# First graph layer's neighbour sum: two column tiles and one pass over the count matrix

## The chip, the cores and the metric

The kernel runs on one core of one Trainium2 chip. The metric is the device time of one execution in microseconds, the median of three runs. A change within 0.2% (26 us) is called the same time here.

## The reference

Four layers of a graph network run one after another over 6,250 nodes of 64 features and 200,000 edges. The change acts in the second of them (`_L1_gnn_ref`), which adds to each node the normalized rows of its edges' sources:

```python
h = jnp.maximum(_layernorm(x, axis=-1), 0.0)
x = x + segment_sum(h[src], dst, num_segments=6250)      # the layer that changes
```

## The kernel before

The nodes are padded to 49 blocks of 128. An earlier stage scatters the edges into a matrix of counts in DRAM, float32, one row for each source and one column for each destination, so that the layer's sum is a dense product: the 64 features of a block of sources are the stationary operand, and the counts stream past them. The result would need 6,272 float32 columns, and PSUM holds 4,096 in a partition, so `dense_sum` goes over the sources twice: first for destination blocks 0 to 24 (3,200 columns), then for 25 to 48 (3,072 columns). Each block of counts comes by one DMA into a ring of three buffers; TensorE gives a buffer free after its last product, and the next load waits for that. After each pass VectorE copies the sum from PSUM, TensorE transposes it by blocks into a small PSUM tile, eight at a time, and VectorE adds those to x; the second pass's products begin only behind this. Nothing else is computed while the stage runs; `channel_layer`, at the end of the program, reads the same matrix by code of its own.

Of the kernel before, what the change touches and what calls it, by code (L numbers as in the profile page):

```python
# [13 lines left out]
N, E, D, HEADS, RELS = 6250, 200000, 64, 4, 24  # L14
P = 128
NB = 50
NBU = 49
# [18 lines left out]
NU = NBU * P  # L36
# [90 lines left out]
class Net:  # L127
# [7 lines left out]
    def sem(self, name, keep=False):  # L135
        self.made += 1
        made = self.nc.alloc_semaphore(f"{name}_{self.made}")
        if not keep:
            self.stage.append(made)
        return made  # L140
# [1306 lines left out]

def dense_sum(net, tag, source, wide, target, add):  # L1450

    nc = net.nc
    RING = 3
    halves = ((0, 25), (25, NBU))
    most = 25 * P
    with Mem(nc, tag) as t:
        cnt = [t.sb(f"cnt{r}", [P, most]) for r in range(RING)]
        turn = t.sb("turn", [wide, most])
        ps = t.ps("ps", [wide, most])
        tp = t.ps("tp", [P, 512])  # L1460
        some = 512 // wide
        count_rows = net.count_d[0:NU * LD].rearrange("(b p c) -> b p c", p=P, c=LD)
        sem = lambda name: net.sem_again("dense_" + name)
        loaded = [sem(f"loaded{r}") for r in range(RING)]
        cnt_free, summed, moved, turned, taken = (sem(x) for x in ("cnt_free", "summed", "moved", "turned", "taken"))
        with nc.Block() as block:

            @block.sync
            def _(sp):
                sp.sem_inc(cnt_free, RING)  # L1470
                n = 0
                for b0, b1 in halves:
                    for b in range(NBU):
                        sp.wait_ge(cnt_free, 1).then_inc(cnt_free, -1)
                        sp.dma_start(cnt[n % RING][:, 0:(b1 - b0) * P], count_rows[b, :, b0 * P:b1 * P]
                                     ).then_inc(loaded[n % RING], 16)
                        n += 1
                sp.wait_ge(cnt_free, RING).then_inc(cnt_free, -RING)

            @block.tensor  # L1480
            def _(pe):
                n = 0
                for b0, b1 in halves:
                    cols = (b1 - b0) * P
                    for b in range(NBU):
                        pe.wait_ge(loaded[n % RING], 16).then_inc(loaded[n % RING], -16)  # L1486
                        for c in range(0, cols, 512):
                            ins = pe.matmul(ps[:, c:min(c + 512, cols)], source(b),  # L1488
                                            cnt[n % RING][:, c:min(c + 512, cols)], start=b == 0, stop=b == NBU - 1)
                        if b < NBU - 1:  # L1490
                            ins.then_inc(cnt_free, 1)
                        else:
                            ins.then_inc(summed, 1)
                        n += 1
                    pe.wait_ge(moved, 1).then_inc(moved, -1)
                    pe.sem_inc(cnt_free, 1)
                    for i, k0 in enumerate(range(0, b1 - b0, some)):
                        if i:
                            pe.wait_ge(taken, 1).then_inc(taken, -1)
                        for k in range(k0, min(k0 + some, b1 - b0)):  # L1500
                            ins = pe.transpose(tp[:, (k - k0) * wide:(k - k0 + 1) * wide],
                                               turn[:, k * P:(k + 1) * P], net.ident[0:wide, 0:wide])
                        ins.then_inc(turned, 1)
                    pe.wait_ge(taken, 1).then_inc(taken, -1)

            @block.vector
            def _(v):
                for b0, b1 in halves:
                    cols = (b1 - b0) * P
                    v.wait_ge(summed, 1).then_inc(summed, -1)  # L1510
                    v.tensor_copy(turn[:, 0:cols], ps[:, 0:cols]).then_inc(moved, 1)
                    for k0 in range(0, b1 - b0, some):
                        k1 = min(k0 + some, b1 - b0)
                        v.wait_ge(turned, 1).then_inc(turned, -1)
                        here = target[:, b0 + k0:b0 + k1, 0:wide]
                        got = tp[:, 0:(k1 - k0) * wide].rearrange("p (k w) -> p k w", w=wide)
                        if add:
                            v.tensor_tensor(here, here, got, ALU.add).then_inc(taken, 1)
                        else:
                            v.tensor_copy(here, got).then_inc(taken, 1)  # L1520

def gather_sum(net, tag, table, index, acc, cols, ones=False):
# [473 lines left out]
def build(nc, a, out):  # L2000
    net = Net(nc, a)
    net.out = out
    dram = lambda name, shape: nc.dram_tensor(name, shape, F32).ap()
    net.src_d = nc.dram_tensor("src_d", [WL * P], I16).ap()
    net.low_d = nc.dram_tensor("low_d", [WL * P], BF16).ap()
    net.loc_d = nc.dram_tensor("loc_d", [WL * P], BF16).ap()
    net.h0_d = dram("h0_d", [NPAD, D])
    net.count_d = dram("count_d", [NU * LD + EP])
    net.rows_d = dram("rows_d", [EP + G * P, ROW])
    net.weight_d = dram("weight_d", [EP, HEADS])  # L2010
    rel_d = [dram(f"rel{i}_d", [NPAD, RELS * D]) for i in range(2)]
    net.spare_d = dram("spare_d", [2, P, 1])
    with nc.allow_non_contiguous_dma("columns of the edge rows, once"), Mem(nc, "all", "right") as m:
        make_constants(net, m)
        first_norm(net)
        with Mem(nc, "edge") as e:
            net.start_src = e.sb("start_src", [P, NB])
            net.first = e.sb("first", [P, NBU])
            with Mem(nc, "lists") as lists:
                index_lists(net, e, lists)  # L2020
                histogram_src(net, e)
            dst_items(net, m, e)
            source_items(net, m, e)
            node_products(net, e)
            net.retire()
            edge_pass(net, e)
        counts = Mem(nc, "counts", "right")
        counts.__enter__()
        net.aidx, net.aval = counts.sb("aidx", [P, T], U32), counts.sb("aval", [P, T])
        net.list_idx = [counts.sb(f"list_idx{i}", [P, LIST], U32) for i in TWO]  # L2030
        net.list_val = [counts.sb(f"list_val{i}", [P, LIST]) for i in TWO]
        net.placed, net.listed, net.lists_done = ([net.sem(f"count_placed{i}", True) for i in TWO],
                                                 net.sem("count_listed", True), 0)
        edge_softmax(net, m)
        net.retire()
        with Mem(nc, "net") as t:
            net.x = t.sb("x", [P, NB, D])
            acc = t.sb("acc", [P, NB * P])
            bias = t.sb("bias", [P, D])
            net.norm, net.rdeg, net.root, net.isqrt = (t.sb(x, [P, NB]) for x in ("norm", "rdeg", "root", "isqrt"))  # L2040
            attention_sum(net, acc)
            with Mem(nc, "l1") as n:
                norm = Norm(net, n)
                after_attention(net, acc, bias, norm)
                dense_sum(net, "l1s", lambda b: norm.blocks[:, b, :], D, net.x, True)
            counts.__exit__(None, None, None)
            with Mem(nc, "l2") as n:
                norm = Norm(net, n)
                norm_of_x(net, norm)
                for i in range(2):  # L2050
                    relation_table(net, f"l2t{i}", norm.blocks, a[f"W{i + 1}"], rel_d[i])
                    gather_sum(net, f"l2s{i}", rel_d[i].rearrange("n (r f) -> (n r) f", f=D), net.grel, acc, D, i == 0)
                    if i == 0:
                        degrees(net, acc)
                    relation_mean(net, f"l2m{i}", acc, norm.blocks, i == 1)
            own = t.sb("own", [P, NB, 3 * D])
            table = t.sb("table", [P, NB, 2 * D])
            norm = Norm(net, t)
            norm_of_x(net, norm)
            channel_layer(net, norm, acc, own, table)  # L2060
# [33 lines left out]
```

## Time and profile before

| what | value |
|---|---|
| median of three runs | 13068.79 us (13058.13 to 13070.67) |
| profiled execution's own time | 13075.33 us |
| its span in the trace | 13073.8 us |
| mean granted TensorE clock, whole span | 0.711 |
| stage's first load issued, last VectorE add begun | 7417.6 us, 7962.9 us |
| loads of the stage | 49 of 1600 KB and 49 of 1536 KB |
| load, issue to landing, min / median / max | 5.9 / 6.2 / 13.2 us |

```text
span 13073.8 us, 143452 instructions
## 1 busy us (share of the span) xinstructions
PE 7279.5 (56%) x29057; PEld 4941.3 (38%) x29057; DVE 6568.5 (50%) x9555; ACT 2672.6 (20%) x5123; POOL 8128.1 (62%) x8196
## 2 busy tenths in 40 slices
PE   5577777777777772045550298333333633333398
PEld 4344444444444441045550033333333333333343
DVE  6588888888898884789990002111111211111112
ACT  0255555555555552011110001000000100000000
POOL 0377777777777772877777500777777377777600
PEclk9888888888888886556665699555555755555598
DMA  1355555555555558056650285111111311111176
GB/s 21 87 153 155 153 152 155 155 152 153 155 155 153 153 155 58 10 175 195 195 182 0 101 293 218 26 26 26 26 26 26 134 26 26 26 26 26 23 257 230
DMA packets 1019328, 1460.43 MB, mean 112 GB/s; under 512 B 500478, under 2 KB 715998, under 8 KB 994001
## 3 DMA queue, kind: packets, MB, share of 16 engines
q1 hardware_dynamic: 634050, 1074.26, 26.8%
q0 software_dynamic: 284800, 382.51, 11.2%
q10 hardware_dynamic: 100368, 2.41, 0.9%
q8 instruction: 43, 0.70, 0.0%
q14 instruction: 67, 0.55, 0.0%
HBM read 946.06 MB, written 512.36 MB: 112 GB/s over the span
## 5 line engine op out<-in xcount | busy, mean ns | idle before, releaser
L1572 POOL DMA_INDIRECT l2s_got<-rel_d,all_grel x3232 | 3076.9, 952 | 1895.6 <-issue 863.8
L1589 PE MATMUL l2s_ps<-l2s_got,l2s_oh 128*128 128x65 f32 (+1 forms) x6464 | 1469.6, 420 | 2579.6 <-DMA l2s_got<-rel_d,all_grel 2579.6
L1589 PEld LDWEIGHTS l2s_ps<-l2s_got,l2s_oh 128*128 128x128 f32 x6464 | 1405.8, 330 | 2644.2 <-issue 2644.2
L883 PE MATMUL edge_z<-edge_w,edge_feats 128*128 128x512 f32 x3232 | 2007.6, 707 | 582.5 <-PEq L880 568.3
L1610 DVE TENSOR_TENSOR l2s_oh<-l2s_iota,all_dloc 128x1024 f32<-128x1024 f32 x404 | 494.5, 1224 | 3528.5 <-DVEq L1615 3528.1
L803 POOL DMA_INDIRECT rows_d<-edge_rows,edge_place x1624 | 1704.3, 1049 | 703.5 <-issue 487.7
L1284 POOL DMA_INDIRECT count_d<-counts_list_val,counts_list_idx x1568 | 1655.9, 1056 | 503.2 <-issue 464.2
L795 POOL DMA_INDIRECT edge_gath<-h_d,edge_idx x1624 | 1617.2, 996 | 494.9 <-issue 494.6
L1388 PE MATMUL at_ps<-at_msg,at_oh 128*128 128x128 f32 x3520 | 736.8, 394 | 676.5 <-PEq L1384 676.5
L886 PE MATMUL edge_z<-edge_products,edge_oh_dstT 128*128 x3232 | 1102.2, 427 | 0.0
L886 PEld LDWEIGHTS edge_z<-edge_products,edge_oh_dstT 128*128 128x128 f32 x3232 | 703.4, 218 | 954.3 <-issue 954.3
L838 ACT ACTIVATE edge_soft<-edge_z 128x1024 f32<-128x1024 f32 x808 | 828.1, 1025 | 1141.8 <-ACTq L849 1136.8
L989 DVE TENSOR_REDUCE edge_dots<-edge_prod 128x16 f32<-128x1024 f32 x808 | 974.5, 1206 | 0.0
L1388 PEld LDWEIGHTS at_ps<-at_msg,at_oh 128*128 128x128 f32 x3520 | 681.7, 297 | 731.4 <-issue 731.4
L883 PEld LDWEIGHTS edge_z<-edge_w,edge_feats 128*128 128x128 f32 x3232 | 650.5, 224 | 720.4 <-issue 653.0
L898 PE MATMUL edge_at<-edge_upto,edge_oh_loT 128*128 128x50 f32 x3232 | 653.3, 284 | 445.3 <-PEq L897 445.3
L844 ACT ACTIVATE edge_soft<-edge_soft 128x1024 f32<-128x1024 f32 x808 | 855.0, 1058 | 30.8
L1488 PE MATMUL l1s_ps<-l1s_cnt,l_h 128*64 128x512 f32 (+1 forms) x1274 | 519.1, 570 | 574.7 <-PEq L1486 574.7
L971 DVE SCALAR_TENSOR_TENSOR edge_rows<-edge_soft,edge_z 128x512 f32<-128x512 f32 x808 | 549.4, 680 | 489.0 <-DVEq L968 489.0
L898 PEld LDWEIGHTS edge_at<-edge_upto,edge_oh_loT 128*128 128x128 f32 x3232 | 498.7, 195 | 667.7 <-issue 590.5
L974 DVE SCALAR_TENSOR_TENSOR edge_prod<-edge_soft,edge_z 128x512 f32<-128x512 f32 x808 | 547.2, 677 | 0.0
L983 DVE TENSOR_TENSOR edge_prod<-edge_rows,edge_att_ps 128x512 f32<-128x512 f32 x808 | 546.9, 677 | 0.0
(391 smaller groups left out, 8658.4 us busy)
## 6 DMA issues: line engine op xcount, KB each, us to landing
at_rows<-rows_d SPq DMA_DIRECT2D x444, 528.0 KB
count_d<-edge_zero SPq DMA_DIRECT2D x202, 994.0 KB
l1s_cnt<-count_d SPq DMA_DIRECT2D x49, 1600.0 KB, 6.3
ch_cnt<-count_d SPq DMA_DIRECT2D x49, 1600.0 KB, 6.4
rel_d<-l2t_out SPq DMA_DIRECT2D x100, 768.0 KB, 3.3
l1s_cnt<-count_d SPq DMA_DIRECT2D x49, 1536.0 KB, 6.0
ch_cnt<-count_d SPq DMA_DIRECT2D x49, 1536.0 KB, 6.0
edge_drow<-loc_d SPq DMA_DIRECT2D x203, 256.0 KB
```

The lines of the kernel that those rows point to most:

```text
L795: pool.indirect_dma_start(out=gath[q][:, j * D:(j + 1) * D], out_offset=None, in_=net.h0_d, in_offset=bass.IndirectOffsetOnAxis(ap=idx[q][ ...
L803: pool.indirect_dma_start(out=net.rows_d, out_offset=bass.IndirectOffsetOnAxis(ap=place[q][:, j:j + 1], axis=0), in_=rows[q][:, j, :], in_ ...
L838: s.activation(soft, z, ACT.Exp).then_inc(exp_made, 1)
L844: s.activation(soft, soft, ACT.Ln, bias=1.0).then_inc(ready, 1)
L883: pe.matmul(z[p % 2][:, t, :], feats[q][:, j * P:(j + 1) * P], w[:, :], start=True, stop=False, skip_group_check=True)
L886: ins = pe.matmul(z[p % 2][:, t, OUTJ:WIDE], oh_dstT[q][:, j * P:(j + 1) * P], products[:, bass.ds(blocks[j], OUTJ)], start=False, stop=Tr ...
L898: ins = pe.matmul(at_hi[:, j, :], oh_loT[q][:, j * P:(j + 1) * P], upto[j % 2][:, :], start=False, stop=True, skip_group_check=True)
L989: v.tensor_reduce(dots[:, tiles, :].rearrange("p t h -> p (t h)"), prod[:, :, :].rearrange("p t (h d) -> p (t h) d", d=D), AX.X, ALU.add). ...
L1284: pool.indirect_dma_start(out=cells, out_offset=bass.IndirectOffsetOnAxis(ap=net.list_idx[i][:, k:k + 1], axis=0), in_=net.list_val[i][:, ...
L1388: ins = pe.matmul(ps[q][:, j, :], oh[q][:, n, :], msg[q][:, n, :], start=k == 0, stop=k == SPAN - 1)
L1572: pool.indirect_dma_start(out=got[k % RING][:, j, 0:cols], out_offset=None, in_=table, in_offset=bass.IndirectOffsetOnAxis(ap=index[:, w:w ...
L1589: ins = pe.matmul(ps_flat[:, bass.ds(blocks[j], wide)], oh[q][:, j, :], got[r][:, j, 0:wide], start=False, stop=True, skip_group_check=True)
```

## The change

`dense_sum` gives way to `first_sum`, which goes over the sources once. A load brings a block's whole row of counts (128 x 6,272 float32, 3,136 KB), again into a ring of three buffers. The lower 25 destination blocks are summed in PSUM partitions 0 to 63 and the upper 24 in partitions 64 to 127, by products that alternate between the two halves, each with the same 128x64 stationary operand. At the end two copies move 64x128 and 128x3072 values, and 25 transposes, four at a time, feed two additions per group, one for the upper blocks and one for the lower.

```diff
-    halves = ((0, 25), (25, NBU))
+    HALF = 25
+    LOW, HIGH = HALF * P, (NBU - HALF) * P
...
-        cnt = [t.sb(f"cnt{r}", [P, most]) for r in range(RING)]
-        turn = t.sb("turn", [wide, most])
-        ps = t.ps("ps", [wide, most])
-        tp = t.ps("tp", [P, 512])
+        cnt = [t.sb(f"cnt{r}", [P, NU]) for r in range(RING)]
+        turn = t.sb("turn", [P, LOW])
+        ps = t.ps("ps", [P, LOW])
+        tp = t.ps("tp", [P, 4, P])
...
+                for b in range(NBU):
+                    r = b % RING
+                    sp.wait_ge(cnt_free, 1).then_inc(cnt_free, -1)
+                    sp.dma_start(cnt[r][:, :], count_rows[b, :, 0:NU]).then_inc(loaded[r], 16)
...
+                for b in range(NBU):
+                    r = b % RING
+                    pe.wait_ge(loaded[r], 16).then_inc(loaded[r], -16)
+                    for c in range(0, LOW, 512):
+                        for half, wide in ((0, LOW), (1, HIGH)):
+                            c1 = min(c + 512, wide)
+                            ins = pe.matmul(ps[half * D:(half + 1) * D, c:c1], norm.blocks[:, b, :],
+                                            cnt[r][:, half * LOW + c:half * LOW + c1], start=b == 0,
+                                            stop=b == NBU - 1, skip_group_check=True) if c < wide else ins
+                    ins.then_inc(summed if b == NBU - 1 else cnt_free, 1)
+                pe.wait_ge(moved, 1)
+                pe.sem_inc(cnt_free, 1)
+                for k in range(HALF):
+                    if k >= 4 and k % 4 == 0:
+                        pe.wait_ge(taken, k // 4)
+                    deep = P if k < HALF - 1 else D
+                    ins = pe.transpose(tp[:, k % 4, 0:deep], turn[0:deep, k * P:(k + 1) * P], net.ident[0:deep, 0:deep])
+                    if k % 4 == 3 or k == HALF - 1:
                         ins.then_inc(turned, 1)
...
+                v.wait_ge(summed, 1)
+                v.tensor_copy(turn[0:D, HIGH:LOW], ps[0:D, HIGH:LOW])
+                v.tensor_copy(turn[:, 0:HIGH], ps[:, 0:HIGH]).then_inc(moved, 1)
+                for n, k0 in enumerate(range(0, HALF, 4)):
+                    k1 = min(k0 + 4, HALF)
+                    k2 = min(k1, NBU - HALF)
+                    v.wait_ge(turned, n + 1)
+                    if k2 > k0:
+                        high = x[:, HALF + k0:HALF + k2, :]
+                        v.tensor_tensor(high, high, tp[:, 0:k2 - k0, D:2 * D], ALU.add)
+                    low = x[:, k0:k1, :]
+                    v.tensor_tensor(low, low, tp[:, 0:k1 - k0, 0:D], ALU.add).then_inc(taken, 1)
```

## Rows read from the trace of the kernel before

**Rows 1.** Windows of the stage: window and its length, each engine's busy time, clock, DMA share.

```profile
7418.00:7424.00 6.00, 0.00 (x0) 0.00 (x0) 0.00 (x0) 0.00 (x0) 0.00 (x0) 0.50 0.92 339
7556.00:7689.00 133.00, 132.89 (x347) 45.93 (x345) 0.00 (x0) 0.00 (x0) 0.00 (x0) 1.00 0.83 306
7710.00:7954.00 244.00, 244.00 (x569) 77.68 (x567) 0.00 (x0) 0.00 (x0) 0.00 (x0) 1.00 0.81 294
7954.00:7967.00 13.00, 2.98 (x25) 2.43 (x24) 8.31 (x6) 0.00 (x0) 0.00 (x0) 0.71 0.01 1
```

**Rows 2.** Timeline between the two passes: start, length, engine, line, operation, idle before.

```profile
7689.04 3.48 DVE L1511 COPY l1s_turn<-l1s_ps 64x3200 f32<-64x3200 f32 x1 [334.08 <-DVEq L1510]
...
7696.61 1.08 PE L1501 MATMUL l1s_tp<-all_ident,l1s_turn 64*128 64x64 f32 x8 [0.98 <-PEq L1499]
7697.84 0.69 DVE L1518 TENSOR_TENSOR net_x<-net_x,l1s_tp 128x512 f32<-128x512 f32 x1 [1.38 <-DVEq L1514]
...
7699.68 2.79 PE L1488 MATMUL l1s_ps<-l1s_cnt,l_h 128*64 128x512 f32 x3 [0.67 <-PEq L1486]
```

More of the change, by code:

```diff
@@ L1444, in _, with first_sum @@
                 done(v.tensor_tensor(both[:, :, 0:D], both[:, :, 0:D], both[:, :, D:2 * D], ALU.add))
-def dense_sum(net, tag, source, wide, target, add):
-    nc = net.nc
+def first_sum(net, norm):
+    nc, x = net.nc, net.x
     RING = 3
-    halves = ((0, 25), (25, NBU))
-    most = 25 * P
-    with Mem(nc, tag) as t:
-        cnt = [t.sb(f"cnt{r}", [P, most]) for r in range(RING)]
-        turn = t.sb("turn", [wide, most])
-        ps = t.ps("ps", [wide, most])
-        tp = t.ps("tp", [P, 512])
-        some = 512 // wide
+    HALF = 25
+    LOW, HIGH = HALF * P, (NBU - HALF) * P
+    with Mem(nc, "l1s") as t:
+        cnt = [t.sb(f"cnt{r}", [P, NU]) for r in range(RING)]
+        turn = t.sb("turn", [P, LOW])
+        ps = t.ps("ps", [P, LOW])
+        tp = t.ps("tp", [P, 4, P])
         count_rows = net.count_d[0:NU * LD].rearrange("(b p c) -> b p c", p=P, c=LD)
-        sem = lambda name: net.sem_again("dense_" + name)
+        sem = lambda name: net.sem("l1_" + name)
         loaded = [sem(f"loaded{r}") for r in range(RING)]
-        cnt_free, summed, moved, turned, taken = (sem(x) for x in ("cnt_free", "summed", "moved", "turned", "taken"))
+        cnt_free, summed, moved, turned, taken = (
+            sem(x) for x in ("cnt_free", "summed", "moved", "turned", "taken"))
         with nc.Block() as block:
@@ L1470, in _ @@
                 sp.sem_inc(cnt_free, RING)
[L1471 to L1477, printed above, removed]
+                for b in range(NBU):
+                    r = b % RING
+                    sp.wait_ge(cnt_free, 1).then_inc(cnt_free, -1)
+                    sp.dma_start(cnt[r][:, :], count_rows[b, :, 0:NU]).then_inc(loaded[r], 16)
                 sp.wait_ge(cnt_free, RING).then_inc(cnt_free, -RING)
@@ L1481, in _ @@
             def _(pe):
[L1482 to L1502, printed above, removed]
@@ L1503, in _ @@
+                pe.wait_ge(moved, 1)
[6 more added lines that the diff above has]
+                    if k % 4 == 3 or k == HALF - 1:
                         ins.then_inc(turned, 1)
-                    pe.wait_ge(taken, 1).then_inc(taken, -1)
@@ L1506, in _ @@
             @block.vector
             def _(v):
[L1508 to L1520, printed above, removed]
+                v.wait_ge(summed, 1)
@@ L2044, in build @@
                 after_attention(net, acc, bias, norm)
-                dense_sum(net, "l1s", lambda b: norm.blocks[:, b, :], D, net.x, True)
+                first_sum(net, norm)
             counts.__exit__(None, None, None)
```

## The prediction

> In both passes TensorE is busy without a gap at full clock, while the DMA engines stand at shares of 0.83 and 0.81 and move 306 and 294 GB/s: the stage is bound by the stream of products, and the loads follow it [rows 1]. All of the stage is on the path, since nothing else runs.
>
> The columns that stream stay the same, about 520 us of them. The question is whether products in the two column halves of the array run side by side. No row of before shows two column tiles; each product uses half of the array's columns, and the two halves share no output, so I take it as likely. The Trainium skill, TensorEngine Tiling (Array Packing), Key Properties, says that different tiles can execute weight loads and matmuls in parallel; no run yet shows it here.
>
> If they do, TensorE needs some 265 us and the loads bind. 306 GB/s at 0.83 and 339 at 0.92 both give about 368 GB/s at a full share [rows 1]. 49 loads of 3,211 KB, 157 MB, then take 428 us; at a share of 0.95, 450 us. The middle turn goes: 10.6 us from the copy to the next product [rows 2]. The last turn grows to seven groups of some 2.2 us behind 3.7 us of copies, about 20 us, and the last block's products add 5 to 10 us. Starting to end, the stage falls from 546 us to 460 to 480 us, so I expect about 78 us less. TensorE then idles a third of the time, and its clock falls after gaps: three records took 2.79 us behind the turn [rows 2], half speed. At half clock a block takes 10.8 us, over the 8.9 of a load, so part of the gain may be lost.
>
> The strongest way to end not faster is that the two tiles run one after the other: 520 us of products remain, the later first landing and longer end cancel the saved turn, and the time is 13070 us.
>
> I predict 12990 us, range 12960 to 13072; faster by over 0.2% 0.74, within 0.2% 0.20, slower 0.06.

## The result

The changed kernel takes 12915.89 us (median of four runs, 12901.32 to 12920.02) beside 13063.46 us for the kernel before in the same session: a ratio of 0.9885, with a 95% interval of 0.987 to 0.990. It is faster by about 148 us, which is nearly twice the forecast 78 us and 44 us under the low end of the range.

The profiled execution took 12901.32 us (span 12899.8 us). From the issue of the first load to the start of the last addition the stage took 7790.9 - 7398.0 = 392.9 us, where it took 7962.9 - 7417.6 = 545.3 us before: 152.4 us less, as much as the gain of the medians. The spans differ by 174 us because the unchanged stages ahead also ended 19.6 us earlier in this execution; the stages behind took 5110 and 5108 us.

These are windows of the stage after, in the columns of [rows 1]: window, length, busy time and instructions of PE, PEld, DVE, ACT and POOL, the granted clock, the DMA share and GB/s.

```profile
7398.00:7408.00 10.00, 0.00 (x0) 0.00 (x0) 0.00 (x0) 0.00 (x0) 0.00 (x0) 0.50 0.92 366
7500.00:7600.00 100.00, 76.86 (x353) 31.60 (x351) 0.00 (x0) 0.00 (x0) 0.00 (x0) 0.98 1.01 431
7600.00:7700.00 100.00, 74.90 (x345) 30.02 (x342) 0.00 (x0) 0.00 (x0) 0.00 (x0) 0.98 1.00 430
7779.00:7792.00 13.00, 5.70 (x21) 3.83 (x21) 5.27 (x15) 0.00 (x0) 0.00 (x0) 0.52 0.00 0
```

TensorE was busy without a gap in [rows 1]; now it stands idle for a quarter of the time, and the DMA engines are full at 430 GB/s (a share of 1.00 or 1.01). The mean granted clock is 0.98 in both long windows; four blocks in which it fell are taken up behind the experiments. The next lines are the timeline after, for two blocks of sources: start, length, engine, line, operation, and in brackets the idle time before and what ended it.

```profile
7506.33 5.55 PE L1485 MATMUL l1s_ps<-l1s_cnt,l_h 128*64 128x512 f32 x26 [1.90 <-PEq L1481]
7506.78 0.17 PEld L1485 LDWEIGHTS l1s_ps<-l1s_cnt,l_h 128*64 128x64 f32 x2 [0.26 <-issue]
7507.21 0.17 PEld L1485 LDWEIGHTS l1s_ps<-l1s_cnt,l_h 128*64 128x64 f32 x2 [0.26 <-issue]
...
7513.78 5.55 PE L1485 MATMUL l1s_ps<-l1s_cnt,l_h 128*64 128x512 f32 x26 [1.90 <-PEq L1481]
```

A block's 26 records, two for each of 13 products, take 5.55 us; before, its 26 records took 5.4 and 5.2 us in two passes, one after the other. A column tile is one half of the array's columns, which here writes one half of the PSUM partitions. Two weight loads begin every 0.43 us, as one for each column tile would; with both halves on one tile, in the last experiment below, it is one every 0.43 us. Then TensorE waits 1.90 us at line 1481, which is the wait for the block's load. Blocks follow each other at 7.45 us. The end of the stage, also from the timeline after, answers to [rows 2]:

```profile
7768.80 5.55 PE L1485 MATMUL l1s_ps<-l1s_cnt,l_h 128*64 128x512 f32 x26 [0.20 <-PEq L1481]
...
7774.46 0.28 DVE L1502 COPY l1s_turn<-l1s_ps 64x128 f32<-64x128 f32 x1 [439.03 <-PE l1s_ps L1485]
7774.66 3.34 DVE L1503 COPY l1s_turn<-l1s_ps 128x3072 f32<-128x3072 f32 x1
...
7780.05 1.01 PE L1495 MATMUL l1s_tp<-all_ident,l1s_turn 128*128 128x128 f32 x4 [1.16 <-DVE net_x L1512]
7781.17 0.42 DVE L1510 TENSOR_TENSOR net_x<-net_x,l1s_tp 128x256 f32<-128x256 f32 x1 [1.42 <-PE l1s_tp L1495]
7781.51 0.41 DVE L1512 TENSOR_TENSOR net_x<-net_x,l1s_tp 128x256 f32<-128x256 f32 x1
...
7790.88 0.22 DVE L1512 TENSOR_TENSOR net_x<-net_x,l1s_tp 128x64 f32<-128x64 f32 x1 [0.59 <-PE l1s_tp L1495]
```

The first line is the products of the last block. The copy of 128 partitions takes no longer than that of 64 (3.34 us here and 3.35 us before, for 3,072 columns each), and the turn, from the first copy to the last addition, takes 16.4 us, in groups of 2.1 us.

### The profile page after: what moved, and what is told of

It reads as the page before. It is cut to its first block and busy times, and to the rows that moved or that the text cites. A ratio compares the mean times of both kernels' runs of the same rounds, so it can differ in the third digit from the quotient of the medians.

```text
span 12899.8 us, 143259 instructions
## 1 busy us (share of the span) xinstructions
PE 7012.8 (54%) x29033; PEld 4855.6 (38%) x29033; DVE 6572.1 (51%) x9561; ACT 2672.4 (21%) x5123; POOL 8123.0 (63%) x8196
## 5 line engine op out<-in xcount | busy, mean ns | idle before, releaser
L838 ACT ACTIVATE edge_soft<-edge_z 128x1024 f32<-128x1024 f32 x808 | 827.5, 1024 | 1136.2 <-ACTq L849 1131.3
L1485 PE MATMUL l1s_ps<-l1s_cnt,l_h 128*64 128x512 f32 (+1 forms) x1274 | 281.7, 587 | 660.9 <-PEq L1481 660.9
## 6 DMA issues: line engine op xcount, KB each, us to landing
l1s_cnt<-count_d SPq DMA_DIRECT2D x49, 3136.0 KB, 16.6
```

The lines of the kernel that those rows point to most:

```text
L838: s.activation(soft, z, ACT.Exp).then_inc(exp_made, 1)
```

## The experiments

The theory: the products of the two column tiles run side by side, this takes TensorE off the path, and then the loads bind at a rate that the DMA engines reach whenever several loads are in flight. The rivals: the single pass with its longer loads gives the gain; and the higher rate comes from the longer rows (25 KB where there were 12.8 and 12.3 KB). Stages in the table run from the issue of the first load to the start of the last addition. Each ratio is to runs of the kernel before in the same session: their medians are 13063.46 us for the changed kernel, 13071.51 us for the one column tile, and 13070.56 us for the others.

| kernel | stage, us | block after block | rate of the loads, GB/s | time, us | ratio to before |
|---|---|---|---|---|---|
| before | 545.3 | 5.4 + 5.2 us (two passes) | 294 to 309 | 13063.46 | 1 |
| changed | 392.9 | 7.45 us | 430 | 12915.89 | 0.9885 (0.987 to 0.990) |
| halves in turn | 414.7 | 7.9 us | 410 | 12952.77 | 0.9904 (0.9887 to 0.992) |
| two loads for a block | 398.2 | 7.6 us | 426 | 12922.42 | 0.9888 (0.9871 to 0.9904) |
| four loads for a block | 407.2 | 7.8 us | 416 | 12946.61 | 0.9902 (0.9882 to 0.9922) |
| three loads in all | 295.3 | 5.5 us | none | 12835.26 (one run) | |
| one column tile | 548.3 | 10.6 us | 305 | 13060.30 | 1.0000 (0.999 to 1.0009) |

### The lower half's products first, then the upper half's

```diff
-                    for c in range(0, LOW, 512):
-                        for half, wide in ((0, LOW), (1, HIGH)):
+                    for half, wide in ((0, LOW), (1, HIGH)):
+                        for c in range(0, LOW, 512):
```

> One pass, the same long loads and the same two column tiles, but all seven products of a block's lower half are issued first and then its six of the upper half, so that neighbours in the order are almost always on one tile. Theory (the gain comes from products of the two tiles running side by side, and that needs them next to each other in the order): a block takes 9.7 to 10.6 us instead of 5.5, TensorE binds again, the stage grows from 393 us to 500 to 545 us and the kernel takes 13020 to 13065 us. Rival (the gain comes from the single pass and its long loads, or the tiles overlap whatever the order): the kernel stays at about 12916 us, within 15 us, and blocks keep following each other at 7.5 us.

Measured: 12952.77 us, and a stage of 414.7 us, 21.8 us more than with the products alternating. That is neither forecast. These are the stage's window and its timeline across one change of tile, in the columns above.

```profile
7430.00:7800.00 370.00, 370.00 (x1223) 132.21 (x1223) 0.00 (x0) 0.00 (x0) 0.00 (x0) 1.00 1.00 410
```

```profile
7500.78 0.14 PEld L1485 LDWEIGHTS l1s_ps<-l1s_cnt,l_h 128*64 128x64 f32 x1 [0.29 <-issue]
7501.20 0.20 PEld L1485 LDWEIGHTS l1s_ps<-l1s_cnt,l_h 128*64 128x64 f32 x3 [0.29 <-issue]
7501.64 0.19 PEld L1485 LDWEIGHTS l1s_ps<-l1s_cnt,l_h 128*64 128x64 f32 x2 [0.23 <-issue]
7502.06 0.19 PEld L1485 LDWEIGHTS l1s_ps<-l1s_cnt,l_h 128*64 128x64 f32 x2 [0.23 <-issue]
7502.55 0.14 PEld L1485 LDWEIGHTS l1s_ps<-l1s_cnt,l_h 128*64 128x64 f32 x1 [0.29 <-issue]
```

TensorE binds again, as the theory said: it is busy for 370.00 of 370.00 us. But a block takes 7.9 us and not 9.7 to 10.6. At each change of tile three steps of 0.43 us in a row hold two or three weight loads instead of one: the tiles overlap around each change for longer than the one step at each change that a block of 9.7 us would leave. The order matters, by 2.4 us a block in TensorE's own pace (7.9 against 5.5), of which the loads hide most. The run doesn't settle what the tiles are worth, since some overlap was left; the last run below was made for that.

### A block's load cut into two, and into four

```diff
-                    sp.dma_start(cnt[r][:, :], count_rows[b, :, 0:NU]).then_inc(loaded[r], 16)
+                    for c0, c1 in ((0, LOW), (LOW, NU)):
+                        sp.dma_start(cnt[r][:, c0:c1], count_rows[b, :, c0:c1]).then_inc(loaded[r], 16)
...
-                    pe.wait_ge(loaded[r], 16).then_inc(loaded[r], -16)
+                    pe.wait_ge(loaded[r], 32).then_inc(loaded[r], -32)
```

> The changed kernel, with a block's load cut into the two loads of the kernel before (1600 and 1536 KB, rows of 12.8 and 12.3 KB), back to back into the same buffer. Theory (before, the DMA engines were slow because only about one load was in flight at a time, and not because rows were short): the rate stays at 425 to 430 GB/s and the kernel at 12916 us, within 15 us. Rival (the longer row of 25 KB gives the higher rate; 368 GB/s, which is 306 at a share of 0.83, is what a row of half the length reaches): the loads take 428 us instead of 376, and the kernel about 12968 us.

The other kernel has four pieces, `(0, 1536), (1536, LOW), (LOW, 4736), (4736, NU)`, and waits for 64.

> The same with four loads for a block, rows of 6.1 to 6.6 KB. Theory (load depth and not row length): rate at least 415 GB/s, the kernel within 20 us of 12916 us. Rival (each row has a fixed cost; from 12.5 KB at 23.0 GB/s and 25.1 KB at 26.9 GB/s per engine about 0.16 us): some 0.35 us for a row of 6.3 KB, 286 GB/s, 550 us of loads, and a kernel of about 13090 us.

Measured: 12922.42 us with two loads and 12946.61 us with four. The DMA view of the kernel with two loads, from 7425 to 7750 us, and the window of the one with four:

```profile
DMA packets 12404, 138.36 MB, mean 426 GB/s; under 512 B 1376, under 2 KB 1376, under 8 KB 1376
```

```profile
7440.00:7800.00 360.00, 279.61 (x1216) 111.21 (x1214) 0.00 (x0) 0.00 (x0) 0.00 (x0) 0.94 1.01 416
```

With the very loads of the kernel before (1600 and 1536 KB, half the row length) the rate is 426 GB/s where 368 would be the rival's, and the kernel stays where it was. Rows of 6 KB cost 3% of the rate (416 for 430) and 14.3 us of stage, far from the 286 GB/s of a fixed cost per row. The four-load kernel is 31 us slower than the changed one by its time (about 22 us by the two ratios), more than the 20 us that the theory allowed: the shorter rows, or the four times as many loads, which this run doesn't tell apart, have a small price, but row length isn't what held the loads back before.

### Only the first three blocks loaded

The other 46 blocks read the ring again, so 46 of 49 loads are left out.

```diff
-                for b in range(NBU):
+                for b in range(RING):
                     r = b % RING
                     sp.wait_ge(cnt_free, 1).then_inc(cnt_free, -1)
...
-                    pe.wait_ge(loaded[r], 16).then_inc(loaded[r], -16)
+                    if b < RING:
+                        pe.wait_ge(loaded[r], 16).then_inc(loaded[r], -16)
...
-                    ins.then_inc(summed if b == NBU - 1 else cnt_free, 1)
+                    if b >= NBU - RING:
+                        ins.then_inc(summed if b == NBU - 1 else cnt_free, 1)
```

> Only the first three blocks' counts are loaded and the ring is read again for the other 46 blocks, so 46 of 49 loads are left out. Theory (the loads bind the changed stage and the products of two tiles run at the 5.5 us a block that the trace shows between waits): 49 x 5.55 = 272 us of products, the stage falls from 393 to 295 to 305 us and the kernel by 85 to 100 us. Rival (the pace of 7.5 us a block is the products' own, or the two tiles disturb each other): the stage stays near 393 us.

Measured in the one run: 12835.26 us, 80.6 us under the changed kernel's median, a little less than the 85 to 100 us expected, with a stage of 295.3 us, as expected. The time fell less than the stage because the stages ahead and behind, which the edit leaves as they were, took 31 us longer than in the profiled execution of the changed kernel, itself the fastest of its four. The window of the products, and from the timeline those of the last 47 blocks:

```profile
7430.00:7680.00 250.00, 246.95 (x1189) 144.92 (x1187) 0.00 (x0) 0.00 (x0) 0.00 (x0) 0.99 0.05 23
```

```profile
7445.34 252.50 PE L1486 MATMUL l1s_ps<-l1s_cnt,l_h 128*64 128x512 f32 x1222 [1.89 <-PEq L1482]
```

From the first product to the first copy, 7429.0 to 7697.9, the 49 blocks take 268.9 us, 5.5 us each with the slow start; the last 47, which follow each other without a gap, take 5.4 us each. So the loads bind the changed stage: the wait for them is worth 97.6 us of stage.

### Both halves on one column tile

Both halves' products go to tile 0 and one sum, so the upper half has none of its own; a further copy takes 3.4 us.

```diff
-                            ins = pe.matmul(ps[half * D:(half + 1) * D, c:c1], norm.blocks[:, b, :],
-                                            cnt[r][:, half * LOW + c:half * LOW + c1], start=b == 0,
-                                            stop=b == NBU - 1, skip_group_check=True) if c < wide else ins
+                            ins = pe.matmul(ps[0:D, c:c1], norm.blocks[:, b, :],
+                                            cnt[r][:, half * LOW + c:half * LOW + c1], start=b == 0 and half == 0,
+                                            stop=b == NBU - 1 and half == 1, skip_group_check=True) if c < wide else ins
...
-                v.tensor_copy(turn[:, 0:HIGH], ps[:, 0:HIGH]).then_inc(moved, 1)
+                v.tensor_copy(turn[D:2 * D, 0:HIGH], ps[0:D, 0:HIGH])
+                v.tensor_copy(turn[0:D, 0:HIGH], ps[0:D, 0:HIGH]).then_inc(moved, 1)
```

> The changed kernel with the same single pass, the same loads, the same order of products and the same number of columns streamed, but both halves' products go to column tile 0 and are summed into the same PSUM partitions 0 to 63 (so the upper half has no sum of its own); a further copy of 64x3072 at the end fills the partitions that it would have filled, about 3.3 us. Theory (the gain is that two tiles run side by side; the single pass alone gives next to nothing): a block takes 13 products of 0.83 us, 10.6 us, TensorE is busy without a gap, the stage grows from 393 us to 545 to 560 us, and the kernel takes 13060 to 13090 us, the time of the kernel before. Rival (the single pass with its steady loads gives most of it, since the block-by-block order of before let TensorE starve or the products of one tile can overlap too): a stage of 400 to 480 us and 12920 to 13000 us.

Measured: 13060.30 us, ratio 1.0000 (0.999 to 1.0009), and a stage of 548.3 us. The window, and the timeline of a block's 26 records with the first of its weight loads:

```profile
7440.00:7900.00 460.00, 460.00 (x1138) 153.32 (x1137) 0.00 (x0) 0.00 (x0) 0.00 (x0) 1.00 0.77 305
```

```profile
7499.51 10.68 PE L1485 MATMUL l1s_ps<-l1s_cnt,l_h 128*64 128x512 f32 x26
7499.94 0.14 PEld L1485 LDWEIGHTS l1s_ps<-l1s_cnt,l_h 128*64 128x64 f32 x1 [0.29 <-issue]
7500.37 0.14 PEld L1485 LDWEIGHTS l1s_ps<-l1s_cnt,l_h 128*64 128x64 f32 x1 [0.29 <-issue]
```

With the single pass, the long loads and the alternating order all kept, but one tile, the gain is gone: 548.3 less the 3.4 us copy is 544.9 us, the stage of before (545.3). The rival of the single pass falls. That two column tiles in two passes would do nearly as well wasn't tried.

## Why the prediction had the cause right and the size too small

**The main cause.** The gain comes from the products of the two column tiles running side by side. With the changed kernel's single pass and loads, but both halves' products on one tile, the kernel took 13060.3 us and the stage 548.3 us, as before; with two tiles 12915.9 us and 392.9 us. Two tiles in two passes were not tried. The forecast named the overlap of the tiles as the open question and took it as likely, without a row that showed it; that was right. The products took 264.7 and 254.6 us in the two passes before, 519.3 us in all; on two tiles the same products took 268.9 us when 46 of the 49 loads were left out. The Trainium skill, TensorEngine Tiling (Array Packing), section Key Properties, says that tiles operate independently and can execute weight loads and matmuls in parallel; these times agree.

**The new bound.** That the loads would bind next was right as well. In the changed kernel TensorE waits 1.90 us for the load of nearly every block of 128 sources, and with 46 of the 49 loads left out the stage falls from 392.9 to 295.3 us.

**The step that failed: "306 GB/s at 0.83 and 339 at 0.92 both give about 368 GB/s at a full share".** The forecast read the rate and the busy share of the DMA engines in two windows of the stage before, divided one by the other, and took the 368 GB/s as the most that full engines give; 157 MB of loads then took 428 to 450 us in its sum. That term was too large: in the changed kernel the loads ran at 430 GB/s. The first load was issued at 7398.0 us, and the last block's products, which wait for the last load, began at 7768.8 us, so the loads took 371 us. This is 57 to 79 us less than the forecast term, and the 152 us of stage miss the forecast 78 us by 74. The other two terms were near: 5.7 us for the last block's products, where the forecast had 5 to 10, and 16.4 us for the turn at the end, where it had about 20.

Here a rate divided by the busy share isn't the rate of full engines. With both halves' products on one column tile the same long loads ran at 305 GB/s and a share of 0.77, which would make 396 GB/s, and these loads reach 430 in the changed kernel. With all of a block's lower products issued before its upper ones the share already read 1.00 at 410 GB/s. The share is the time in which an engine has a packet under way, and these figures show that it doesn't tell how fast the packet moves.

Two of the forecast's smaller figures don't follow from its own terms. The terms add up to 453 to 480 us, where it wrote 460 to 480; and products of 5.4 us beside loads of 8.9 us would leave TensorE idle for 39% of the time, where it wrote a third. A quarter was measured, as the loads were faster.

**Why the loads were slow before.** It wasn't their shorter rows. With a block's load cut back into the two loads of before, the changed kernel moved 426 GB/s and took 12922.4 us. Before, TensorE freed a buffer every 5.4 us in the first pass, and a load of 1,638 KB (1600 in the profile's units of 1,024 bytes) in that time is 303 GB/s, about the 306 that were read: TensorE's pace set the rate. On one column tile it was the same, 3,211 KB every 10.6 us, or 303 GB/s, with rows twice as long. A load took 6.2 us (median) to land before, so that little more than one was in flight; in the changed kernel it took 16.6 us with blocks 7.45 us apart, so that about two were. Before, the rate also had a dip at each change of load. The DMA view of the kernel before, from 7450 to 7500 us in 40 slices of 1.25 us, shows it:

```profile
GB/s 410 440 92 215 399 451 225 184 358 430 338 154 276 420 410 154 205 451 420 133 174 420 451 266 164 287 430 399 184 164 461 399 133 215 420 440 236 184 328 440
```

The crests of 420 to 460 GB/s lie about the 430 that the changed kernel reached, and the troughs of 92 to 215, nine of them for the nine loads issued here, are the dips. The other place to read it was the start of that stage, where all three buffers are free and three loads are in flight. This is the same view from 7417 to 7431 us, in slices of 0.35 us:

```profile
GB/s 0 0 0 0 402 146 73 146 366 439 439 475 329 475 402 439 366 476 439 402 402 475 475 402 402 475 439 402 439 402 512 293 512 439 439 366 475 439 329 110
DMA packets 426, 4.92 MB, mean 351 GB/s; under 512 B 42, under 2 KB 42, under 8 KB 42
```

The mean of 351 GB/s, like the 339 of the first 6 us that the forecast divided, holds some 2.5 us from the first issue in which little moved; behind them the slices have a mean of 430. At 430 GB/s the 157 MB take 366 us; with the forecast's other terms that makes 391 to 396 us, beside the 392.9 us measured. The Trainium skill, DMA: Bandwidth & Descriptors, section Where 436 GB/s comes from, has a fabric ceiling of 435 GB/s, and this case's 430 agrees. The same section says that the HBM side, at about 358 GB/s, binds for transfers from HBM to SBUF; here, with one core at work, 430 GB/s were measured on such a transfer, so that limit did not bind.

**The loss of clock.** The forecast feared that TensorE's clock would fall in the gaps and give part of the gain back. It did fall now and then, but it cost nothing. The first two blocks began at the half level of the clock, and in four of the other 47, after waits of 2.0 to 2.8 us, it dropped there again for a while (0.51 from 7762.3 to 7765.7 us in one of them), and the block took 7.25 us where the rest took 5.55. This is such a block with the one behind it, and the window around the drop, whose mean clock is 0.66:

```profile
7693.23 7.25 PE L1485 MATMUL l1s_ps<-l1s_cnt,l_h 128*64 128x512 f32 x26 [2.31 <-PEq L1481]
7700.68 5.55 PE L1485 MATMUL l1s_ps<-l1s_cnt,l_h 128*64 128x512 f32 x26 [0.20 <-PEq L1481]
```

```profile
7693.00:7698.00 5.00, 4.77 (x16) 1.81 (x18) 0.00 (x0) 0.00 (x0) 0.00 (x0) 0.66 1.05 452
```

The next block still began 7.45 us later: the wait for its load, in brackets, shrank from the usual 1.90 us to 0.20 us and took up the loss. No block took the 10.8 us at half clock that the forecast set against a load.

**The turn.** The forecast had 10.6 us saved between the passes, and 20 us of turn at the end. The end took 16.4 us, where the last turn of before took 8.6 to its last addition. With both halves on one tile the single pass came out even with the two: the first product began 10.1 us behind the first issue where it had been 6.7, and this and the longer end took back what the turn in the middle had cost. A VectorE copy of 128 partitions from PSUM took the time of one of 64 (3.34 and 3.35 us for 3,072 columns).

## What to carry to other kernels

When a product fills half of the array's columns and TensorE binds, put the products on two column tiles and order them so that neighbours are on different tiles. Here, in float32, that took the products from 519.3 to 268.9 us. For the floor that the loads then set, don't divide a mean rate by the busy share: look for the stretch in which several loads are in flight, or for the crests between the troughs, and take that rate. A stage that overlaps loads and products goes to the next bound and no further: here halving TensorE's time was worth 152 us, and another 98 us wait behind the loads. And look at single blocks for the clock, as a mean of 0.98 hid four blocks that ran in part at half speed.

## What the runs showed of the hardware that was not expected

- The two column tiles overlap even where the products aren't alternated. With seven products of one tile and then six of the other, a block took 7.9 us, between 5.5 (alternating) and 10.6 (one tile). At each change of tile three steps of 0.43 us held two or three weight loads instead of one; what in the engine's order allows this the runs don't show.
- Row length hardly matters to the loads once several are in flight: 430 GB/s with rows of 25 KB, 426 with 12.3 to 12.8 KB, and 416 with 6.1 to 6.6 KB in four loads for a block.
- Loads at 430 GB/s did not slow the products: pairs of weight loads began every 0.43 us beside them, as they did with nearly all loads left out, and a block's products took 5.55 us where blocks without a gap between them took 5.4.
